# A four-layer graph network on one core: four gather buffers, no empty batches, a reordered node stage, and unread matrix products in the second edge stage

**Profile.** How to read it: one execution, slowest core, us unless ns; L and a number is a source line. 1 busy time by engine, 2 the same in 40 slices (tenths; PEclk the granted TensorE clock), 3 DMA queues, 4 the chain that set the end, 5 groups by cost and what they waited for, 6 DMA issues and landing times. The chain is left out here.

```text
span 5676.0 us, 96075 instructions
## 1 busy us (share of the span) xinstructions
PE 4385.1 (77%) x26680; PEld 3175.9 (56%) x26831; DVE 3785.3 (67%) x6492; ACT 2393.1 (42%) x6327; POOL 3818.8 (67%) x3378
## 2 busy tenths in 40 slices
PE   4999999999678888884566655656878778469997
PEld 3555454455366666663555555544545445269996
DVE  5777777777632222225566666667888888789997
ACT  2998898989500000000244444430111111167774
POOL 3888888888377777771477777756777777335553
PEclk7999999999865565565677888778999999779998
DMA  3333333333111111111111111114555555211111
GB/s 88 76 77 79 80 77 76 79 77 81 23 39 39 39 39 39 39 39 7 30 39 39 39 39 39 39 24 131 132 132 132 132 142 137 48 53 49 49 49 32
DMA packets 488872, 369.54 MB, mean 65 GB/s; under 512 B 354945, under 2 KB 377922, under 8 KB 488826
## 3 DMA queue, kind: packets, MB, share of 16 engines
q1 hardware_dynamic: 377491, 268.82, 16.9%
q0 software_dynamic: 104448, 94.21, 11.2%
q10 hardware_dynamic: 6886, 5.96, 0.3%
HBM read 333.06 MB, written 35.55 MB: 65 GB/s over the span
## 5 line engine op out<-in xcount | busy, mean ns | idle before, releaser
L802 POOL DMA_INDIRECT edge_src_rows<-table_wh,edge_gather_idx x816 | 1119.8, 1372 | 262.9 <-issue 260.6
L696 POOL DMA_INDIRECT edge_src_rows<-table_h,edge_gather_idx x816 | 774.4, 949 | 349.4 <-issue 258.9
L696 POOL DMA_INDIRECT edge3a_src_rows<-table_h,edge3a_gather_idx x816 | 770.1, 944 | 321.2 <-issue 257.0
L696 POOL DMA_INDIRECT edge_cat<-table_hn,edge_gather_idx x816 | 776.1, 951 | 279.8 <-issue 260.3
L830 PE MATMUL edge_sums_ps<-edge_onehot_src,edge_halves 128*128 128x512 bf16 (+1 forms) x4181 | 879.9, 358 | 103.5 <-DVE edge_onehot_src L902 98.0
L1064 DVE TENSOR_TENSOR layers_accT<-layers_accT,edge_sums_ps 64x128 f32 (+1 forms) x1632 | 360.7, 280 | 744.0 <-PE edge_sums_ps L1178 715.1
L830 PEld LDWEIGHTS edge_sums_ps<-edge_onehot_src,edge_halves 128*128 128x128 f16 x4284 | 389.4, 100 | 533.9 <-DVE edge_onehot_src L902 103.6
L902 DVE TENSOR_SCALAR edge_onehot_src<-layer_node_row,edge_src_col,edge_magnitude 128x3136 bf16<-128x3136 f16 x612 | 672.4, 1100 | 1.6 <-PE edge_sums_ps L830 1.6
L869 ACT ACTIVATE edge_onehot_src_act<-edge_distance,edge_magnitude,edge_minus_magnitude 128x3136 bf16<-128x3136 f16 x204 | 612.2, 3001 | 10.4
L1525 PE MATMUL edge3a_z_ps<-Wz,edge3a_both_ends_t 128*128 128x396 f32 x1632 | 588.8, 512 | 7.2 <-DVE edge3a_terms L1612 5.9
L864 ACT ACTIVATE edge_distance<-layer_node_row,edge_src_col 128x3136 f16<-128x3136 f16 x204 | 591.9, 2901 | 2.8 <-ACT edge_onehot_src_act L869 0.4
(11 more groups left out here) (310 smaller groups left out, 7798.0 us busy)
## 6 DMA issues: line engine op xcount, KB each, us to landing
edge_dst_row<-in_dst_row SPq DMA_DIRECT2D x102, 512.0 KB
edge3a_dst_row<-in_dst_row SPq DMA_DIRECT2D x102, 512.0 KB
edge_window<-table_wh SPq DMA_DIRECT2D x816, 32.5 KB
edge_edge_attr<-in_ea SPq DMA_DIRECT2D x102, 256.0 KB
edge3a_window<-table_h SPq DMA_DIRECT2D x816, 32.0 KB
kept_rows<-edge3a_src_rows SPq DMA_DIRECT2D x102, 256.0 KB
edge3b_src_rows<-kept_rows SPq DMA_DIRECT2D x102, 256.0 KB
edge_src_rows<-table_wh,edge_gather_idx POOLq DMA_INDIRECT x816
```

The costliest lines, as they stand in the source:

```text
L696: nc.gpsimd.indirect_dma_start(self.slot(h, j), None, self.table[:, :], bass.IndirectOffsetOnAxis(ap=self.idx[h][:, j:j + 1], axis=0)).the ...
L802: nc.gpsimd.indirect_dma_start(g[q][:, j, :], None, k.t_wh[:, :], bass.IndirectOffsetOnAxis(ap=idx[q][:, j:j + 1], axis=0)).then_inc(gathe ...
```

**Timings so far.**

| what | us |
|---|---|
| median of 3 runs | 5682.22 (5679.6 to 5685.24) |
| the profiled execution's own time | 5678.13 |
| its span | 5676.0 |
| GpSimd busy | 3818.8 (67%) |
| TensorE busy | 4385.1 (77%) |
| VectorE busy | 3785.3 (67%) |
| ScalarE busy | 2393.1 (42%) |

**Computes.**

```python
h = relu(layernorm(x)); x = x + L0(h, ...)        # weights from the cosine of both ends, segment sums
h = relu(layernorm(x)); x = x + L1(h, src, dst, edge_attr_32, ...)
h = relu(layernorm(x)); x = x + L2(h, edge_attr_64, src, dst, ...)
h = relu(layernorm(x)); x = x + L3(h, ...)        # six heads, softmax over each node's edges

def L1(x, ...):
    msg = relu(x[src] + edge_attr @ We + be)
    h = (1 + eps_gin) * x + segment_sum(msg, dst)
    h = relu(h @ W1 + b1) @ W2 + b2
    return layernorm(leaky_relu(h, 0.2)) * gamma + beta

def mlp(x, w, b, W, c): return leaky_relu((layernorm(x) * w + b) @ W.T + c, 0.01)

def L2(z, edge_z, src, dst, ...):
    hn, he = mlp(z, node...), mlp(edge_z, edge...)            # 64 -> 32 each
    emb_edge = mlp(concat(hn[src], he), red...)               # 64 -> 64
    emb_local = mlp(concat(hn, 0), red...)
    return (segment_sum(emb_edge, dst) + emb_local) / (deg + 1)
```

**Modification.**

- Every stage leaves out the batch that holds padding alone (101 batches instead of 102; in the first edge stage, the gathers and sums of ten tiles). Zeros for the scores of that batch are stored during the setup.
- The gather buffers, their indices and the edge data of the second and third edge stage have four buffers instead of two; in stage 3a the gathers alone have four.
- The second node stage works in chunks of four blocks, with ScalarE copying out of PSUM, layer norm's weights folded into the matrices, and the first two batches of gathers of the next stage issued as soon as the table is stored.
- In the second edge stage TensorE makes three products of 128x128 by 128x512 ahead of each batch's messages, into a PSUM tile that nobody reads after that.
- The other changes (loops by parity for four buffers, `fetch` of the early scores at pair 35 instead of 34) follow from these.

```diff
+USED = -(-E // ROWS)
...
+def empty(last, h):
+
+    return last and h >= USED - (BATCHES - 2)
+
+
+def used_batch(t, h):
+
+    return not empty(not more(t, 1), h)
+
+
+def behind_one(t, q, m, h):
+
+    return (t, 1, q, m) if h == 0 else (t + 1, 0, 1 - q, m + q)
...
+def tiles_of(t):
+
+    return min(2 * B, -(-E // P) - t * 2 * B) if isinstance(t, int) else 2 * B
...
+                sp.wait_ge(zero_ready, 1)
+                for n in range(USED, BATCHES):
+                    sp.dma_start(k.scores_d[:, n:n + 1].rearrange("h a b e -> h (a b) e"), zeros[:, :]
+                                 ).then_inc(zero_stored, 16)
...
-                transposed(pe, k, ps, k.h).then_inc(hT_ready, 1)
-                pe.wait_ge(gin_ready, 1)
-                for o, w in chunks:
-                    last = pe.matmul(ps[0:D, o:o + w], k.W1[:, :], k.acc[1][0:D, o:o + w],
-                                     start=True, stop=True)
-                last.then_inc(m1_ready, 1)
-                pe.wait_ge(r_ready, 1)
-                for b in range(NB):
-                    last = pe.matmul(ps[:, b * D:(b + 1) * D], k.hT[:, b * P:(b + 1) * P],
-                                     k.W2[:, :], start=True, stop=True)
-                last.then_inc(m2_ready, 1)
-                pe.wait_ge(h_ready, 1)
-                transposed(pe, k, ps, k.t2).then_inc(zT_ready, 1)
-                pe.wait_ge(zTs_ready, 1)
-                for b in range(NB):
-                    last = pe.matmul(ps[:, b * D:b * D + HALF], k.hT[:, b * P:(b + 1) * P],
-                                     k.nW[:, :], start=True, stop=True)
-                last.then_inc(n_ready, 1)
...
+                for blocks in chunks:
+                    turn(k.h, D, blocks, hT_ready)
+                first(0)
+                pe.wait_ge(ones_ready, 1)
+                for g in range(1, len(chunks)):
+                    first(g)
+                    second(g - 1)
+                second(len(chunks) - 1)
+
+                pe.wait_ge(copied, len(banks))
+                for blocks in chunks:
+                    pe.wait_ge(h_ready, 1 if blocks[-1] in parts[0] else 2)
+                    turn(k.h, D, blocks, zT_ready)
+                for g, blocks in enumerate(chunks):
+                    pe.wait_ge(zTs_ready, g + 1)
+                    last = apply(k.nWc[:, :], D, HALF, blocks)
+                    if g % 2 or g == len(chunks) - 1:
+                        last.then_inc(n_ready, 1)
+
+                pe.wait_ge(hn_ready, 1)
+                for blocks in chunks:
+                    turn(k.wh, HALF, blocks, lT_ready)
+                for g, blocks in enumerate(chunks):
+                    pe.wait_ge(lTs_ready, g + 1)
+                    last = apply(k.rR[0:HALF, 0:D], HALF, D, blocks)
                 last.then_inc(e_ready, 1)
...
-                pool.wait_ge(gin_ready, 1)
-                nc.gpsimd.memset(k.acc[0], 0.0)
-                pool.wait_ge(lT_ready, 1)
-                nc.gpsimd.memset(k.acc[1], 0.0)
+                nc.gpsimd.memset(k.hT[D:D + 1, :], 1.0).then_inc(ones_ready, 1)
+                pool.wait_ge(ones_ready, 1)
+                nc.gpsimd.memset(k.wh[:, :, HALF:D], 0.0).then_inc(ones_ready, 1)
+                pool.wait_ge(ones_ready, 2)
+                pool.wait_ge(gin_ready, len(chunks))
+                nc.gpsimd.memset(k.acc[0], 0.0).then_inc(cleared, 1)
+                pool.wait_ge(h_ready, 2)
+                pool.wait_ge(cleared, 1)
+                nc.gpsimd.memset(k.acc[1], 0.0).then_inc(cleared, 1)
+                pool.wait_ge(cleared, 2)
+
+                pool.wait_ge(stored, 16)
+                for h in (0, 1):
+                    ga.first(nc, pool, h)
...
-                act.activation(k.hT[0:D, :], ps[0:D, 0:NPAD], ACT.Relu, bias=k.b1[:, :]).then_inc(r_ready, 1)
-                for _ in range(4):
-                    norm.act(act)
...
+                relu(0)
+                for g in range(1, len(chunks)):
+                    relu(g)
+                    if g > 1 and not g % 2:
+                        copy(g // 2 - 1)
+                for i in range((len(chunks) - 1) // 2, len(banks)):
+                    copy(i)
+                norm.act(act)
...
-                norm.dve(dve, step, k.t2[:, :, :], k.h[:, :, :], k.t1[:, :, :])
-                step(dve.tensor_tensor(k.t2[:, :, :], k.t2[:, :, :], rows_over(k.nlw[:, :], NB), ALU.mult))
-                dve.tensor_tensor(k.t2[:, :, :], k.t2[:, :, :], rows_over(k.nlb[:, :], NB),
-                                  ALU.add).then_inc(h_ready, 1)
-                dve.wait_ge(zT_ready, 1)
-                dve.tensor_copy(k.hT[0:D, :], ps[0:D, 0:NPAD]).then_inc(zTs_ready, 1)
-                dve.wait_ge(n_ready, 1)
-                step(dve.memset(k.wh[:, :, HALF:D], 0.0))
-
-                step(dve.tensor_copy(k.wh[:, :, 0:HALF], m2[:, :, 0:HALF]))
-                dve.scalar_tensor_tensor(k.wh[:, :, 0:HALF], k.wh[:, :, 0:HALF], 0.01,
-                                         k.wh[:, :, 0:HALF], ALU.mult, ALU.max).then_inc(hn_ready, 1)
+                step(dve.tensor_reduce(s[:, 0, :], k.x[:, :, :], AX, ALU.add))
+                norm.centered(dve, step, k.h[:, :, :], k.x[:, :, :], k.t1[:, :, :])
+                norm.inverse(dve, step)
+                for part in parts:
+                    at = k.h[:, rows(part), :]
+                    dve.scalar_tensor_tensor(at, at, 0.0, over(s[:, 3, rows(part)], D), ALU.max,
+                                             ALU.mult).then_inc(h_ready, 1)
+                dve.wait_ge(h_ready, 2)
...
+
+                step(dve.tensor_reduce(s[:, 0, :], k.h[:, :, :], AX, ALU.add))
+                norm.centered(dve, step, k.local[:, :, :], k.h[:, :, :], k.t1[:, :, :])
+                norm.inverse(dve, step)
+                for i, bank in enumerate(banks):
+                    at = k.wh[:, rows(bank), 0:HALF]
+                    dve.wait_ge(n_ready, i + 1)
+                    step(dve.tensor_tensor(at, m2[:, rows(bank), 0:HALF], over(s[:, 3, rows(bank)], HALF), ALU.mult))
+                hn = k.wh[:, :, 0:HALF]
+                step(dve.tensor_tensor(hn, hn, rows_over(k.nc[:, :], NB), ALU.add))
+                dve.wait_ge(ones_ready, 2)
+                dve.scalar_tensor_tensor(hn, hn, 0.01, hn, ALU.mult, ALU.max).then_inc(hn_ready, 1)
                 dve.wait_ge(hn_ready, 1)
...
-        self.idx = [c.sb(f"gather_idx{h}", [P, B], I32) for h in (0, 1)]
+        self.idx = [c.sb(f"gather_idx{b}", [P, B], I32) for b in range(4)]
         self.gate = c.sem("pool_gate")
-        self.idx_loaded = [c.sem(f"idx_loaded{h}") for h in (0, 1)]
-        self.gathered = [c.sem(f"gathered{h}") for h in (0, 1)]
-
-    def load(self, sp, t, h):
-        wait_past(sp, self.gathered[h], B * 16 * t)
-        sp.dma_start(self.idx[h][:, :], self.k.src_t[:, bass.ds(t * 2 * B + h * B, B)]
-                     ).then_inc(self.idx_loaded[h], 16)
-
-    def gather(self, nc, pool, t, h, kept=None):
-        n = 2 * t + h + 1
-        pool.wait_ge(self.idx_loaded[h], 16 * (t + 1))
-        pool.wait_ge(self.free, n)
+        self.idx_loaded = [c.sem(f"idx_loaded{b}") for b in range(4)]
+        self.gathered = [c.sem(f"gathered{b}") for b in range(4)]
+
+    def load(self, sp, t, h, q, m):
+        b = 2 * q + h
+        wait_past(sp, self.gathered[b], B * 16 * m)
+        sp.dma_start(self.idx[b][:, :], self.k.src_t[:, bass.ds(t * 2 * B + h * B, B)]
+                     ).then_inc(self.idx_loaded[b], 16)
+
+    def gather(self, nc, pool, t, h, q, m, kept=None):
+        b = 2 * q + h
+        pool.wait_ge(self.idx_loaded[b], 16 * (m + 1))
+        wait_past(pool, self.free, 2 * t + h - 1)
         if kept:
-            wait_past(pool, kept[h], 16 * t)
+            wait_past(pool, kept[b], 16 * m)
 
         pool.sem_inc(self.gate, 1)
+        for j in range(B):
+            nc.gpsimd.indirect_dma_start(
+                self.slot(b, j), None, self.table[:, :],
+                bass.IndirectOffsetOnAxis(ap=self.idx[b][:, j:j + 1], axis=0)).then_inc(self.gathered[b], 16)
+
+    def first(self, nc, pool, h):
+        pool.wait_ge(self.idx_loaded[h], 16)
         for j in range(B):
             nc.gpsimd.indirect_dma_start(
                 self.slot(h, j), None, self.table[:, :],
                 bass.IndirectOffsetOnAxis(ap=self.idx[h][:, j:j + 1], axis=0)).then_inc(self.gathered[h], 16)
 
-    def loop(self, nc, pool, kept=None):
-        def body(t, last):
-            self.gather(nc, pool, t, 0, kept)
-            self.gather(nc, pool, t, 1, kept)
-        pairs(pool, body)
+    def loop(self, nc, pool, kept=None, begun=False):
+        def body(t, q, m):
+            if begun and isinstance(t, int) and t == 0:
+                return
+            for h in (0, 1):
+                if used_batch(t, h):
+                    self.gather(nc, pool, t, h, q, m, kept)
+        by_parity(pool, body)
...
-                    for j in range(PB):
```

(118 more changed lines are left out.)

299 lines of the change are left out of this document (194 added, 105 removed).

**Outcome.** Run time went down by 3.0%.

The changed kernel takes 5510.52 us (median of 8 runs, 5500.59 to 5514.31) against 5680.45 us of the kernel before in the same comparison: a ratio of 0.970 with a 95% interval of 0.9689 to 0.9711, 170 us less. The span of the profiled execution went from 5676.0 to 5513.2 us, 162.8 us less.

What follows compares the result with a forecast made beforehand. GpSimd issuing gathers was taken to pace four stages; padding 53, gathers behind the store 33 and work ahead of it 30 us made 116 off 5682, so 5566 us. No range was given; the strongest opposite case was 5905 us.

Steps and rivals of the forecast that it cites:

- GpSimd paces the four edge stages: Four edge stages: GpSimd issuing gathers sets the pace, 1.69 us a gather in the first, about 1.27 us in the others.
- going from two buffers to four adds nothing in steady state: Edge stages: a batch of eight gathers takes 10.1 us and GpSimd hardly waits for a free buffer, so no gain.
- The padding: Gathers left out: 17 us in the first stage, 30 us in three stages, about 6 us in the last; together 53 us.
- The node stage: Second node stage: 33 us from gathers starting right after the table's store, about 30 us more ahead of the store.
- The first half, up to the store: Second node stage ahead of the store: transposes, copies and norms overlap products, some VectorE passes go; about 30 us.
- The second half: Behind the table's store: first gather starts right after it, two batches' 20 us run beside the stage's rest; 33 us.
- The products that nobody reads: Second edge stage: three unread products hide behind the gathers at clock 0.96; counted as nothing, perhaps 3 us gained in the tail.
- The way in which the forecast saw them do harm: Second edge stage: clock stays low, TensorE paces it at about 13.5 us a batch, adding 340 us; no chance given.

**Why the prediction was right in direction and too small.**

The forecast was 116 us less, 5566 us; measured were 170 us less, 5510.52 us. The main cause of the measured 170 us is the sum of three things, all in the sequence of gathers that paces the kernel or at its ends, and each was shown by itself. With the old second node stage put back the kernel lost about 78 us. With the batch that holds padding alone computed again it lost about 65 us. The third was not in the forecast: the change doubled the semaphores that count the landed gathers in three of the stages, and 22 pauses of 1.75 us in GpSimd's issue went away, 38 us in the traces. (A pause is an idle time of about 2.05 us ahead of a gather in place of the usual 0.30 us.) With nothing but the number of these semaphores doubled, in all four stages, the kernel before became 44 us faster (ratio 0.9922, 0.9905 to 0.9938). Together they are 181 us; each of the two timed differences is uncertain by some 11 us, and the third edge stage gave 10 us back.

The two traces differ by 162 us, and from the 116 us of the forecast one comes there so: 38 to 39 us for the pauses, 13 us in the tails of three stages (the time from a stage's last gather to its end) and 7 us more in the node stage, less 10 us for longer gathers in the third edge stage and 3 us in the setup.

- **That GpSimd paces the four edge stages was right.** Between 1700 and 1800 us it issued 81 gathers before the change and 80 after it, with TensorE's granted clock at 0.61 and 0.84 of full speed, between its two levels of 1.2 and 2.4 GHz. And of the 49 us that 28 pauses make in the four stages, 44 us came off the kernel's time when they alone went.
- **That going from two buffers to four adds nothing in steady state is the step that failed.** The forecast divided the issue time by the number of gathers and took 0.32 us as the fixed price of one. It was a mean of two things: 0.30 us ahead of nearly every gather, and about 2.05 us once in 112. Buffers alone did not matter to the pauses: with two buffers and four semaphores the third edge stage had none, and with two semaphores it had seven, though its four index tiles stayed. But the change brought four semaphores with its four buffers, and 22 pauses went, 38 us that the sum lacked. For 21 of them, the series, the runs show that it was the semaphores; the 22nd, in stage 3a (the scores of the fourth layer), stayed when the semaphores alone were doubled, and why the changed kernel has not got it is open. The trace of the kernel before already gave 2.1 us for the longest single wait where the mean is 0.32 us; the forecast made no use of it.
- **The padding was forecast at 53 us and cost about 65 us.** The gathers left out were counted rightly: 17 us in the first stage, 10 us in each of three, 6 us in the last. Missing was the tail. Gathers of padding land late: TensorE began the last batch of the second edge stage 6.6 us after the last issue ended before the change, 3.3 us after it, and 6.2 us again with the padding back. Two more stages have such a tail; with the padding back the three together grew by about 10 us.
- **The node stage was forecast at 63 us and came to 70 us in the traces, about 78 us when it was put back alone.** The mechanism was right in both halves: the store is issued 81 us after the last gather instead of 130 us, and the first gather follows it by 6.5 us instead of 41.5 us. The first half, up to the store, was undersized, 30 us where the trace has 48 us less; some 6 us of those lie ahead of the node stage, in the tail named above. The second half, forecast at 33 us, came to 28 us: the first gather follows the store 35 us sooner, but from it to the third batch it takes 27.2 us instead of 20.0 us.
- **The products that nobody reads gave little, as forecast.** Without them the stage's gathers took 1013.2 us from first to last, against 1013.0 us with them. The way in which the forecast saw them do harm, TensorE staying at the low clock and pacing the stage at 13.5 us a batch, did not happen: the granted clock went to 0.84, and TensorE was busy 9.1 us of a batch's 10. (The forecast's own terms, 8.3 us and three products of 2.04 us at the low clock, make 14.4 us, and at a clock of 0.96 about 9 us where it says 8.) Taking the products out cost 6.1 us in the traced execution and about 11 us by the ratios, whose intervals overlap; 3 us had been allowed. The trace has 2.6 us in the messages of the last batch (5.6 us instead of 3.0 us) and most of the rest in the node stage's first products. In between the products fill time that TensorE otherwise spends waiting for gathers: in the 800 us from 1700 us on it waited 70.1 us for them after the change, 133.3 us before, and 133.0 us with the products alone taken out. The Trainium skill, "TensorE: Matmul & The Clock Gate", section "HAM oscillation — how this bites in real kernels", tells of a kernel whose products in each turn of the loop are shorter than its wait for data, and which falls back to the low clock in every turn. This trace does not show that case: without the unread products TensorE was busy 667 us of those 800, five times as long as it waited, and the granted clock was at 0.60 all the same; with them it was at 0.84.
- **Given back.** In the third edge stage a gather took 964 ns on average, against 951 ns before, 10.5 us over the stage. Behind the first sixteen, 67 gathers there last over 1 us, against 32 before, most of them while VectorE works on the messages. That is an overlap that was seen, not a cause that was tested; with the kernel before and only its semaphores doubled the mean was 959 ns, so the four buffers can't be all of it.

What stays open is why two semaphores lead to a pause after every 112th gather and four to none. The runs show that it is the number of semaphores that count the landed gathers, and not buffers, index tiles, how far GpSimd runs ahead of the readers, or the loop; they don't show what GpSimd does in those 2 us.

**What to carry to other kernels.**

Where one engine issues the same instruction hundreds of times, look at the longest idle time beside the mean: 0.32 us on average here hid 29 pauses of 2 us, and a second semaphore for the same buffer, without another buffer, was worth 44 us of 5686 us. Overlap the next stage's gathers with the end of a node stage as soon as their table is stored, and leave whole batches of padding out, since they cost their issue and land late besides. Filler that raises TensorE's clock is worth only what TensorE itself sets: here the tail of a stage, not its pace.

**What the runs showed of the hardware that was not expected.**

- With gathers counted on two semaphores, GpSimd pauses about 2.05 us ahead of the 114th gather of a stage and every 112th after that. This was so with eight and with sixteen gathers between two changes of semaphore, and the count began anew in each stage of the kernel before. Where two semaphores were put into the third edge stage of the changed kernel, whose first sixteen gathers are issued early, the first pause stood ahead of the 130th gather, again with 112 from one to the next. With four semaphores the series is gone, in all four stages.
- Gathers of padding, whose 128 indices are all the same row, land later and later: in the second edge stage of the kernel before the last eight landed 4.5 to 7.4 us after their start, each later than the one before, where the stage's median is 2.5 us. That the repeated row is the reason was not tested.
- The mean gather of the first edge stage differed between profiled executions without any change to it, from 1370 to 1383 ns, which is 10 us over 806 gathers; differences between runs that are smaller than that are not explained here.
